# Maxima from 65-row matmuls, transposed probability sums, and a new place for VectorE's work on a finished head

### What is the reference?

```
q, k = rms_norm(q, g_q), rms_norm(k, g_k)
logits = einsum('bhqd,bhkd->bhqk', q, k) * d ** -0.5
attn = softmax(logits, axis=-1)
o = einsum('bhqk,bhkd->bhqd', attn, v)
return o + o @ W_out
```

### What does the change do?

The maxima now read 65 rows. Row 64 of the keys is -1 already (it is set once, for each of the two buffers, and is now set before the first maximum). Row 64 of the queries is set to zero by a new memset once per pair, so it adds nothing. `sums` no longer multiplies with a column of ones; it transposes `prob_sum` into the whole of one bank and VectorE sums 4 x 128 columns there. `invert` and `add_shares` stand behind the maxima of their slot, and the first head's `add_shares` one slot later.

```diff
 def invert(gp, hh):
     e.wait_ge(h_den, 2 * gp + hh + 1)
-    e.reciprocal(den_inv[:, :, hh], banks[:, TURN, 0:OWN]).then_inc(h_inv, 1)
+    e.tensor_reduce(den[:], banks[:, TURN, :].rearrange("p (q n) -> p q n", n=P), axis=AX, op=ALU.add).then_inc(h_row, 1)
+    e.wait_ge(h_row, 2 * gp + hh + 1)
+    e.reciprocal(den_inv[:, :, hh], den[:]).then_inc(h_inv, 1)
...
+def zero_row(gp):
+    e.memset(pair_a[gp % 2][DH:DH + 1, :, 0:HALF].bitcast(F32), 0.0).then_inc(c_zero, 1)
...
-                    if s == SUM0:
-                        add_shares(gp, 0)
-                        invert(gp, 0)
-                    if gp and s == SUM1:
-                        add_shares(gp - 1, 1)
-                        invert(gp - 1, 1)
                     if gp and s == WIDEN:
                         widen(gp - 1)
                     if gp and s == SHARE_OUT:
                         share_out(gp - 1)
+                    if gp == 0 and s == ZERO:
+                        minus_row(1)
+                    if prepares(gp) and s == ZERO:
+                        zero_row(gp + 1)
...
                         for m in PEAKS_NEXT.get(s, ()):
                             row_max(gp + 1, m)
+                    if s == SUM0:
+                        invert(gp, 0)
+                    if s == SUM0 + 1:
+                        add_shares(gp, 0)
+                    if gp and s == SUM1:
+                        invert(gp - 1, 1)
+                        add_shares(gp - 1, 1)
...
 def maximum(gp, m):
...
+                if m == 0:
+                    e.wait_ge(c_zero, gp + 1)
+                    if gp < 2:
+                        e.wait_ge(c_minus, gp + 1)
...
-                e.matmul(banks[:, MAXB + m % 2, :], a[0:DH, hh, q * P:(q + 1) * P], a[0:DH, hh, cols(1 + c)],
+                e.matmul(banks[:, MAXB + m % 2, :], a[0:DH + 1, hh, q * P:(q + 1) * P],
+                         a[0:DH + 1, hh, cols(1 + c)],
                          start=True, stop=True).then_inc(m_mm, 1)
...
 def sums(gp, hh):
...
-                    i = e.matmul(banks[:, TURN, q:q + 1], prob_sum[:, hh, q * P:(q + 1) * P], one[:], start=True, stop=True)
+                    i = e.transpose(banks[:, TURN, q * P:(q + 1) * P], prob_sum[:, hh, q * P:(q + 1) * P], ident)
```

More of the change, by code:

```diff
@@ L132, in cond_block @@
     ident = identr[:].bitcast(F32)
-    one = sb("one", [P, 1])
     maxima = sb("maxima", [P, 2, DH + OWN], F32R)
@@ L140, in cond_block @@
     den_inv = sb("den_inv", [P, OWN, 2])
+    den = sb("den", [P, OWN])
     prefix, thr = state[:, 0:1], state[:, 2:3]
@@ L189, in cond_block @@
     d_out = [sem(f"d_store{c}") for c in range(2)]
-    c_pool, c_caps, c_par, c_parT, c_cnd, c_gain, c_minus = (
-        sem(n) for n in ("c_pool", "c_caps", "c_par", "c_parT", "c_cnd", "c_gain", "c_minus"))
+    c_pool, c_caps, c_par, c_parT, c_cnd, c_gain, c_minus, c_zero = (
+        sem(n) for n in ("c_pool", "c_caps", "c_par", "c_parT", "c_cnd", "c_gain", "c_minus", "c_zero"))
     k_max, k_exp, k_key, k_cond, k_prod, k_pool, k_high, k_done = (
@@ L208, in cond_block @@
         sem(n) for n in ("t_s", "t_hi", "t_ex", "t_lo", "t_sum", "t_pv", "t_ev"))
-    h_den, h_add, h_inv, h_wide, h_bc, h_on, h_hi, h_ev = (
-        sem(n) for n in ("h_den", "h_add", "h_inv", "h_wide", "h_bc", "h_on", "h_hi", "h_ev"))
+    h_den, h_row, h_add, h_inv, h_wide, h_bc, h_on, h_hi, h_ev = (
+        sem(n) for n in ("h_den", "h_row", "h_add", "h_inv", "h_wide", "h_bc", "h_on", "h_hi", "h_ev"))
     o_id, o_hi, o_lo, o_mm, o_add = (sem(n) for n in ("o_id", "o_hi", "o_lo", "o_mm", "o_add"))
@@ L224, in cond_block @@
     PEAKS_OWN = {0: (12,), 1: (13,), 2: (14, 15)}
-    SUM0, SUM1, WIDEN, SHARE_OUT, ROW0, ROW1, HEADS_SPLIT = 8, 0, 1, 2, 14, 3, 9
+    SUM0, SUM1, WIDEN, SHARE_OUT, ROW0, ROW1, HEADS_SPLIT, ZERO = 8, 0, 1, 2, 14, 3, 9, 1
     W_SPLIT = {0: 0, 1: 1, 2: 2, 4: 3, 5: 4, 6: 5, 7: 6, 8: 7}
@@ L344, in _ @@
             e.memset(maxima[:].bitcast(F32), 0.0).then_inc(c_pool, 1)
-            e.memset(one[:], 1.0).then_inc(c_pool, 1)
             for t in range(T):
@@ L909, in _ @@
             minus_row(0)
+            zero_row(0)
             tile_low(0, 4)
@@ L959, in _ @@
                         mean_squares(gp + BATCH_DONE[s][0], BATCH_DONE[s][1])
-                    if gp == 0 and s == T:
-                        minus_row(1)
                     if gp == PAIRS - 1 and 2 <= s < 2 + KT:
@@ L1093, in scores @@
                     e.wait_ge(q_dve, TURNS * (gp + 1))
-                    if gp < 2:
-                        e.wait_ge(c_minus, gp + 1)
                 wait(e, t_ex, w - 1)
@@ L1173, in _ @@
             e.wait_ge(d_par, 48)
-            e.wait_ge(c_pool, 9)
+            e.wait_ge(c_pool, 8)
             e.transpose(banks[:, NORM, 0:PARAMS], params, ident[0:PARAMS, 0:PARAMS]).then_inc(c_par, 1)
@@ L1206, in _ @@
             keep_warm(WARM)
-            e.wait_ge(c_pool, 10)
+            e.wait_ge(c_pool, 9)
             part_row()
```

### What did one profiled run look like?

One profiled execution on the slowest core, in us unless ns is written; L12 is line 12 of the kernel. 1 busy time (PEld: TensorE's weight loads), 2 busy tenths in 40 slices (PEclk: granted clock), 3 DMA queues, 4 the chain that ended last, 5 costly groups with the idle time before them and its releaser, 6 DMA issues.

```text
span 859.7 us, 11203 instructions; the slowest of 8 cores (851.9 to 859.7 us)
## 1 busy us (share of the span) xinstructions
PE 742.9 (86%) x4007; PEld 571.2 (66%) x4007; DVE 601.9 (70%) x1155; ACT 425.7 (50%) x772; POOL 339.3 (39%) x273
## 2 busy tenths in 40 slices
PE   0279999987679698999899899899899899969898
PEld 0057766663379577868668678777777777836676
DVE  6987799998755467467767767657776676768922
ACT  4566676744354346355455445435635634546610
POOL 3710000000244337446646646535645653346510
PEclk9999999997889899699999999699999999977899
DMA  8960000000200200200200200010020000080002
GB/s 246 313 199 2 2 1 1 1 1 1 98 1 2 74 1 1 74 0 1 72 3 1 69 5 1 27 47 1 2 73 1 1 0 1 2 293 1 1 0 99
DMA packets 30615, 36.91 MB, mean 43 GB/s; under 512 B 1472, under 2 KB 26080, under 8 KB 29280
## 3 DMA queue, kind: packets, MB, share of 16 engines
q1 hardware_dynamic: 30560, 36.20, 13.9%
HBM read 32.00 MB, written 4.19 MB: 42 GB/s over the span
## 4 chain that ended last, share of the span: by engine, by line
PE 49%; DVE 25%; issue 13%; POOL 9%; ACT 2%; DMA 1%; SPq 0%; DVEq 0%; POOLq 0%; ACTq 0%
PE banks L1034 20%; DVE mask L605 7%; PE banks L1167 5%; PE banks L1070 4%; PE banks L1184 4%; POOL prob_low L330 4%; PE banks L1113 3%; POOL w_low L306 3%; PE banks L1118 2%; PE banks L1098 2%; PE banks L1100 2%; POOL scale L324 2%; PE banks L985 1%; DVE tot L635 1%; DVE prob_sum L804 1%
## 5 line engine op out<-in xcount | busy, mean ns | idle before, releaser
L330 POOL TENSOR_TENSOR prob_low<-prob,prob_high 128x512 fp32r<-128x512 f32 x128 | 179.6, 1405 | 132.0 <-PE banks L1118 108.8
L1034 PE MATMUL banks<-w_high,xh 128*128 128x256 f32 (+1 forms) x512 | 175.5, 343 | 33.3 <-DVE values L754 16.9
L1034 PE MATMUL banks<-w_low,xh 128*128 128x256 f32 (+1 forms) x512 | 171.9, 336 | 0.0
L1034 PE MATMUL banks<-w_high,xl 128*128 128x256 f32 (+1 forms) x512 | 170.8, 334 | 0.0
L445 ACT ACTIVATE prob_high<-banks 128x512 fp32r<-128x512 f32 x128 | 76.8, 600 | 158.2 <-PE banks L1100 157.6
L1034 PEld LDWEIGHTS banks<-w_high,xh 128*128 128x128 f32 x512 | 105.6, 206 | 46.5 <-DVE values L754 18.5
L491 ACT ACTIVATE mask<-keys,state 128x3584 bf16<-128x3584 f32 (+1 forms) x32 | 98.7, 3083 | 46.3 <-DVE state L640 43.7
L790 DVE TENSOR_REDUCE half_max<-banks 128x1 f32<-128x512 f32 x128 | 85.9, 683 | 45.2 <-PE banks L1070 44.7
L804 DVE TENSOR_TENSOR prob_sum<-prob_sum,prob 128x512 f32<-128x512 f32 x112 | 109.6, 978 | 4.6 <-ACT prob L450 3.9
L1034 PEld LDWEIGHTS banks<-w_high,xl 128*128 128x128 f32 x512 | 105.3, 206 | 7.6 <-issue 7.0
L1034 PEld LDWEIGHTS banks<-w_low,xh 128*128 128x128 f32 x512 | 106.5, 208 | 5.5 <-issue 4.7
(11 more groups left out here) (185 smaller groups left out, 1277.1 us busy)
## 6 DMA issues: line engine op xcount, KB each, us to landing
w_full<-in_L_cond_W_qkv SPq DMA_DIRECT2D x24, 512.0 KB, 7.5
wemb<-in_L_cond_W_emb SPq DMA_DIRECT2D x1, 8192.0 KB, 33.4
x_full<-in_L_cond_W_out SPq DMA_DIRECT2D x8, 512.0 KB, 9.3
x_own<-in_x SPq DMA_DIRECT2D x4, 512.0 KB, 7.8
x_rest<-in_x SPq DMA_DIRECT2D x4, 512.0 KB, 12.5
x_scr<-x_own SPq DMA_DIRECT2D x1, 2048.0 KB, 7.7
residual<-x_scr SPq DMA_DIRECT2D x1, 2048.0 KB, 17.4
out_x<-residual SPq DMA_DIRECT2D x8, 256.0 KB, 3.6
```

The costliest lines, as they stand in the source:

```text
L330: e.tensor_tensor(prob_low[:, w % 2, :], prob[:, w % 2, :], prob_high[:, w % 3, :].bitcast(F32), ALU.subtract).then_inc(t_lo, 1)
L1034: i = e.matmul(proj(t)[:, a0:3 * P], a[:, k, t * P:(t + 1) * P], b[gp % 2][:, k, a0:3 * P], start=(n == 0), stop=(n == TILE_MM - 1), skip_ ...
```

### What were the times without the change?

| what | value |
|---|---|
| time, median of 3 | 862.43 us (862.06 to 863.22) |
| profiled execution | 861.41 us, span 859.7 us |
| TensorE matmuls busy | 742.9 us (86%) |
| VectorE busy | 601.9 us (70%) |
| ScalarE busy | 425.7 us (50%) |
| GpSimd busy | 339.3 us (39%) |
| mean granted TensorE clock, slowest core | 0.921 |
| 465 to 530 us, one pair: TensorE, VectorE busy | 60.09 us, 45.70 us of 65 |
| one `row_max` reduction, 128 x 512 to 128 x 1 | 683 ns |
| one `minus_row` memset, 1 x 2048 | 1,765 ns |
| one reciprocal in `invert`, 128 x 4 | 178 ns |
| one `add_shares`, 64 x 512 | 982 ns |

### Faster or slower?

New time over old: 0.9599, so faster.

The changed kernel takes 828.25 us (827.05 to 829.22, 4 runs), the kernel before in the same comparison 862.83 us. The ratio is 0.9599, with a 95% interval of 0.9583 to 0.9616: faster by 34.6 us. Of the executions reported further down, one with the 65-row maxima alone (862.58 us) and one with the new order alone (880.31 us) ran in a slower state with a lower granted clock on one die; the ratios leave them out, the medians do not.

A forecast was written before the change was run, and what follows sets the result against it. TensorE was taken to bound the attention stage; of 46 to 59 us freed, losses to VectorE's waits and work leave about 4.3 us per pair, some 34 us, giving 828 us, with 812 to 846 us as the range.

The forecast's parts named there:

- set the pace in the attention stage: Attention stage: TensorE is the limiting engine, busy 60.09 of 65 us in one pair, against 45.70 us of VectorE.
- The maxima were said to cost: 64-row maximum matmuls in attention: broken overlap costs 0.28 to 0.38 us each, 36 to 49 us over 128.
- The sums were said to free: 16 sums on TensorE: transposes instead of products with eight weight loads give back about 10 us.
- about 18 us more: VectorE's added work: two reductions and a memset per pair, some 2.3 us, or 18 us in all.
- four of sixteen maxima and a fifth of the rest: TensorE's saving lost to VectorE in attention, leaving about 4.3 us per pair, some 34 us.
- The term for the maxima: Waits for a maximum's reduction, mostly in late slots: the saving of four of sixteen maxima is taken as lost.
- The fifth for the rest: Attention stage: about a fifth of TensorE's saving left after the lost maxima is eaten by VectorE.
- the new place of VectorE's work: Slot 8: putting the finished head's work behind the maximum takes about 0.9 us out of the way.
- The way to the other side: VectorE's 18 us land in TensorE's waits, the granted clock falls, time is about 872 us; chance of slower 0.04.

### Why was the prediction nearly right, and where it missed?

The main cause of the 34.6 us is the 65th row of the maxima. Changed alone in the kernel before, it took 862.85 us to 830.68 us; taken out of the changed kernel alone, it took 828.25 us back to 858.42 us (851.79 to 859.51 in five runs). A 64-row matmul of 512 columns among matmuls of 65 and 128 rows started 0.33 us after the one before and held the next for 0.43 us, where 65 rows take 0.23 and 0.24 us. With the kernel before changed only so that two 64-row maxima stand in a row where a slot has two, the second cost 0.23 us, and the kernel took 850.67 us against 862.59 us: the cost lies in the step between the two heights.

- TensorE was said to set the pace in the attention stage. That held: with the 65-row maxima alone its busy time fell by 43.8 us, and 32.2 us of that reached the end.
- The maxima were said to cost 0.28 to 0.38 us too much each, 36 to 49 us in all. Measured alone, 43.8 us of TensorE's busy time, 0.34 us each.
- The sums were said to free about 10 us of TensorE. Measured alone, 12.4 us, and the time fell by 5.2 us, some of which may be a higher clock (0.928 against 0.921 on the slowest cores).
- VectorE was said to get about 18 us more. It is busy for 620.4 us instead of 601.9, 18.5 us more; 16 reductions of 680 ns and 8 memsets of 912 ns make 18.2 us. That the total fits so well is luck in part, as the new sums alone already added 19.4 us and the 65 rows alone 5.2 us.
- Of the 46 to 59 us freed, four of sixteen maxima and a fifth of the rest were said to be lost to waits for VectorE, so that 34 us remain: from the middle of the range, a loss of some 18 us. Measured: 59.5 us freed, 34.6 us off the time, and 25.3 us of new idle time. What was freed and what was lost each came out about 7 us above the middle, and the two errors cancel; that the time came within 0.3 us of the 828 us is luck.
- The term for the maxima was the right size: the waits for a maximum's reduction grew from 9.9 to 20.0 us, by 10.1 us, where four of sixteen at 0.28 to 0.38 us make 9 to 12 us. They did not grow at four maxima of a pair, but mostly at one, the first maximum of a pair's first slot (a pair of heads takes 16 slots, 0 to 15, one head and 128 keys each), from 1.18 to 2.29 us in six places.
- The fifth for the rest, some 8 us, was too small, and not all of it is VectorE's: the idle time outside the waits for a maximum's reduction grew by 15.2 us. The wait for the values' low half, which VectorE makes, grew from 16.9 to 19.3 us, that for the widened reciprocals from 1.9 to 6.7 us, and that for the weights' low half, which GpSimd makes, from 10.7 to 16.4 us. GpSimd's 1.74 us power also stands ahead of the normalisation behind which the maximum waits.
- The step that failed is the new place of VectorE's work. It was said to take about 0.9 us out of the way in slot 8 of each pair, a gain. Alone, it made the kernel 2.7 us slower (865.58 us against 862.85 us). TensorE had not waited for a maximum's reduction in slot 8: six of the seven such waits stand in slot 0, and they were 1.18 us each with the new place alone too. The seventh was shorter, but as short on five of the eight cores before. The granted clock of the slowest core was 0.909, against 0.921 before; that the clock is the reason for the loss is argued, not shown. Beside the new sums the place made no clear difference: 857.63 us with the new sums alone, 858.42 us for the changed kernel with 64-row maxima, whose new memset stayed in.
- The way to the other side, VectorE's 18 us landing in the waits and the clock falling to make 872 us, did not come about. The waits did grow, but the granted clock of the median core rose from 0.922 on either die to 0.939 and 0.938.

### What carries over to other kernels?

Look at the distance between the starts of matmuls, not at their durations or at the busy share: a matmul of 64 rows among taller ones cost 0.34 to 0.38 us more here than one of 65 rows with the same 512 columns (TensorE's busy time over the 128 maxima, with 65 rows put into the kernel before, and taken out of the changed one: 43.8 and 48.8 us). If a zero row can be added, try it (830.68 us against 862.85 us here); if not, issue the matmuls of 64 rows behind one another (850.67 us without any new row, against 862.59 us). When TensorE gets faster, ask which waits do not move with it: here waits took back 25 of 59 us, and most of them were for VectorE and GpSimd. Before moving work out of a wait's way, look in the trace whether the wait is there: in slot 8 it was not.

### What did the hardware show unexpectedly?

- The break depends on rows, not on columns: a matmul on 64 columns of weights is followed after 0.23 us, one on 64 rows among taller ones after 0.43 us, both with 512 columns streamed.
- A product with a single column is not cheap when its weights are new: four of them took eight weight loads and 1.09 us in the kernel before, and four transposes of the same data four loads and 0.59 us.
- Cores with the same program and other data differed in granted clock within one run, and in span with it: 850.6 us at 0.928 and 863.3 us at 0.909 with the order alone changed. There TensorE stood at 1.2 GHz for 17 us behind a wait of 2.46 us, twice on the slower core and once on the faster; behind other waits of the same length the clock came back sooner.
